# A two-layer convolution kernel: map loads on two DMA-issuing engines, another order on VectorE, and row scans on pairs of columns

**Profile.** How to read it: one execution, slowest core, us unless ns; L and a number is a source line. 1 busy time by engine, 2 the same in 40 slices (tenths; PEclk the granted TensorE clock), 3 DMA queues, 4 the chain that set the end, 5 groups by cost and what they waited for, 6 DMA issues and landing times. The chain is left out here.

```text
span 7246.6 us, 191824 instructions
## 1 busy us (share of the span) xinstructions
PE 5263.3 (73%) x72024; PEld 2056.3 (28%) x72024; DVE 6478.4 (89%) x6987; ACT 2760.0 (38%) x3334; POOL 3824.9 (53%) x4116
## 2 busy tenths in 40 slices
PE   0001777777777777777777777788888888888888
PEld 0000332223233332333333322233333333333333
DVE  9998888888888888888888878799999999999999
ACT  0000555555555555555555555222222222222222
POOL 0001788888888787888888878322222222222222
PEclk9999888888888888888888889899999999999999
DMA  9996677777777887778777788898888888888886
GB/s 410 425 426 259 207 252 244 244 249 247 240 254 244 246 257 232 259 251 259 252 253 257 254 240 246 319 330 308 308 307 307 311 286 308 311 311 309 309 309 221
DMA packets 524922, 2039.32 MB, mean 281 GB/s; under 512 B 159424, under 2 KB 159808, under 8 KB 393328
## 3 DMA queue, kind: packets, MB, share of 16 engines
q1 hardware_dynamic: 339568, 1359.62, 51.3%
q0 software_dynamic: 184832, 671.50, 30.1%
HBM read 1208.47 MB, written 822.28 MB: 280 GB/s over the span
## 5 line engine op out<-in xcount | busy, mean ns | idle before, releaser
L605 PE MATMUL banks<-win,wa 32*32 32x512 f32 x32768 | 2470.0, 683 | 581.7 <-DMA win<-maps 390.9
L768 POOL DMA_DIRECT2D out_y<-yt x1024 | 611.0, 603 | 2041.5 <-ACT yt L792 2008.4
L615 PE MATMUL banks<-xs,w_mix_now 32*32 32x512 f32 x8192 | 1326.6, 683 | 311.6 <-DVE gated L578 196.7
L792 ACT ACTIVATE yt<-banks,st 128x512 f32<-128x512 f32 x1024 | 648.4, 684 | 1984.1 <-PE banks L830 1913.0
L615 PE MATMUL banks<-gated,w_mix_now 32*32 32x512 f32 x8192 | 1283.0, 656 | 42.6 <-issue 42.3
L432 POOL TENSOR_TENSOR fs<-fs,xs 128x2048 f32<-128x2048 f32 x256 | 1160.3, 4532 | 188.2 <-DVE ups_rows L553 185.4
L422 POOL DMA_DIRECT2D win<-maps x2048 | 1038.4, 510 | 259.3 <-DMA maps<-max_rows 138.8
L605 PEld LDWEIGHTS banks<-win,wa 32*32 32x32 f32 x32768 | 879.7, 111 | 928.9 <-issue 880.9
L442 ACT ACTIVATE banks<-banks,vecs 128x1024 f32<-128x1024 f32 x512 | 557.1, 1088 | 1376.6 <-PE banks L605 1376.4
L569 DVE TENSOR_REDUCE pool_max<-xs 128x256 f32<-128x1024 f32 x512 | 599.9, 1213 | 343.8 <-DMA xs<-in_x 343.2
L518 DVE SCALAR_TENSOR_TENSOR fs<-banks,fs 128x1024 f32<-128x1024 f32 x512 | 623.7, 1218 | 179.3 <-ACT banks L442 173.2
(11 more groups left out here) (86 smaller groups left out, 6674.4 us busy)
## 6 DMA issues: line engine op xcount, KB each, us to landing
xa<-in_x SPq DMA_DIRECT2D x128, 2048.0 KB, 23.7
xs<-in_x POOLq DMA_DIRECT2D x256, 1024.0 KB, 11.2
x<-fs SPq DMA_DIRECT2D x256, 1024.0 KB, 5.1
ups<-ups_rows SPq DMA_DIRECT2D x256, 1024.0 KB, 8.6
xt<-x SPq DMA_DIRECT2D x256, 1024.0 KB, 8.3
up<-ups SPq DMA_DIRECT2D x128, 2048.0 KB, 11.6
out_y<-yt POOLq DMA_DIRECT2D x1024, 256.0 KB, 9.0
win<-maps POOLq DMA_DIRECT2D x2048, 64.0 KB, 5.3
```

Of the source, the lines that this page charges most:

```text
L605: last = pe.matmul(banks[lanes(a), 4 + 2 * e + g, :], wa[lanes(r), h, e, :], win[lanes(r), (u - ATTEND) % 2, place, SHIFTS * h:SHIFTS * h ...
L615: last = pe.matmul(banks[lanes(a), 2 * e + g, :], w_now[lanes(a), i, :], src[lanes(a), W * (2 * g + e):W * (2 * g + e + 1)], start=(i == 0 ...
L768: pool.dma_start(y_v[bass.ds(P * g + HALF * half, HALF), j, bass.ds((STRIP // 2) * tile + PAIRS * p, PAIRS)], yt[HALF * j:HALF * (j + 1), ...
L792: act.activation(yt[:, p % 2, half, t, :], psum[2 * (pair % 4) + half][:, 0:W], ACT.Identity, bias=st[:, 6 + half:7 + half]).then_inc(y_ou ...
```

**Starting point.**

| what | before |
|---|---|
| time, median of 3 runs (range) | 7270.93 us (7250.12 to 7278.2) |
| time of the profiled execution | 7248.11 us, its span 7246.6 us |
| stretch 1500 to 4400 us (second stage), 2900 us: busy | PE 2194.03, DVE 2405.67, ACT 1579.11, POOL 2401.57 us; granted clock 0.87; DMA share 0.78 |
| stretch 4700 to 7240 us (third stage), 2540 us: busy | PE 2245.09, DVE 2521.66, ACT 628.36, POOL 591.09 us; granted clock 1.00; DMA share 0.85 |
| second stage, 2000 to 4000 us: additions `fs<-fs,xs` on POOL | 134, so 14.9 us for a tile |
| there, DVE's `pool_max` waits for DMA `xs<-in_x` | 176.5 us |
| there, PE's attention matmuls wait for DMA `win<-maps` | 200.8 us |
| third stage, 5500 to 6500 us: scans in each direction on DVE | 97, so 10.3 us for a chunk of 4 rows |
| there, DVE's fills of odd columns, `right` and `left` | 1218 and 1220 ns each |
| median from issue to landing, `xs<-in_x` and `win<-maps` | 11.2 and 5.3 us |

**Task.**

```python
# layer 0 on xn = groupnorm(x), 16 groups
xb = xn.reshape(B, C, H//2, 2, W//2, 2)
gate = sigmoid((max(xb, (3, 5)) + mean(xb, (3, 5))) * mlp_w + 2 * mlp_b)
product = xb * gate (each 2x2 patch by its gate)
fs = conv1x1(concat([product, xn], 1), conv_w) + conv_b
maps = concat([max(fs, over channels), mean(fs, over channels)], 1)      # 2 maps per image
x1 = x + sigmoid(conv7x7(maps, convout_w, 'SAME') + convout_b) * fs
# layer 1 on v = groupnorm(x1), 16 groups
down, up = cummax(v, axis=2), cummax(v, axis=2, reverse=True)
right, left = cumulative maxima of v along a row, from the left and from the right
y = x1 + conv1x1(concat([v, the four maxima], 1), W) + b
```

**Change tried.** In the second stage SyncE issues half of the window loads (rows r = 0 and 1 of the window's four blocks), GpSimd the other half, each with semaphores of its own, and TensorE waits for both. The four stores of the mean map become one, with the means placed 8 partitions apart. On VectorE the upward maxima (SUMMED) move to the front of a body, ahead of the second product. In the third stage `duo` and `restart` go; each row has its own scan in each direction, which takes both columns of a pair as its two operands, and the downward maxima stand between the scans to the right.

```diff
--- before.py
+++ after.py
@@ -276,7 +276,9 @@
             x1_stored = [sem(f"x1_stored{u}") for u in range(UNROLL)]
             up_stored = [sem(f"up_stored{u}") for u in range(UPS)]
             maps_stored = [sem(f"maps_stored{u}") for u in range(2)]
             win_loaded = [sem(f"win_loaded{u}") for u in range(2)]
+            win_loaded_pool = [sem(f"win_loaded_pool{u}") for u in range(2)]
             (weights_loaded, biased, bias_set, cleared, w_scaled, x_pair_sums, pool_sums, pool_maxes, gate_ins, gates, gateds,
              convs_a, convs_b, fs_a, fs_b, reduced, means, maxes, means_out, maxes_out, atts_a, atts_b, sigs_a, sigs_b,
              products_a, products_b, x1s, up_rows, up_cleared, squares) = (s_[k] for k in names)
@@ -288,8 +290,10 @@

             POOLED, GATED, MIXED, MAPPED, WINDOW, ATTEND, ADDED, SUMMED = 0, 1, 2, 3, 5, 6, 7, 8
             W_SETUP = 4 * 2 + 1 + TAPS * SET
-            MAP_DMAS, WIN_DMAS = 16 * 2 * ROWS, 16 * 2 * SET
+            MAP_DMAS, WIN_DMAS = 16 * (1 + ROWS), 16 * SET
             MEAN_BANK, MAX_BANK = 2, 3
+
+            SPREAD = LANES // SET
             IMG_MAPS, ROW_MAPS = (H + STRIP) * 2 * W, 2 * W
             mix_half = [banks[:, 2 * e:2 * e + 2, :] for e in range(2)]
             att_half = [banks[:, 4 + 2 * e:6 + 2 * e, :] for e in range(2)]
@@ -342,15 +346,35 @@

                     def body(img, j, u):

+                        if got := stage(img, j, u, WINDOW):
+                            at, t, n = got
+                            k = (u - WINDOW) % 2
+
+                            if isinstance(n, int) and n == N - 1:
+                                sp.wait_ge(maps_stored[1], MAP_DMAS * (N // 2))
+                            else:
+                                sp.wait_ge(maps_stored[1 - k], MAP_DMAS * (uses(img, j, u - WINDOW + 1, 2) + 1))
+                            passed(sp, passed_sp)
+                            wait(sp, atts_b, n - 1)
+                            passed(sp, passed_sp)
+                            for r in range(SET // 2):
+                                (a, h), (a_next, h_next) = windows_of(r)
+                                first = maps[bass.ds(SET * at + a, 1), bass.ds(first_row(t) + 2 * h, TAPS + 1)]
+                                step = (a_next - a) * IMG_MAPS + 2 * (h_next - h) * ROW_MAPS
+                                rows = bass.AP(first.tensor, first.offset, [[W, 2 * (TAPS + 1)], [step, 2], [1, W]],
+                                               first.const_val, first.runtime_checks)
+                                for tap in range(SHIFTS):
+                                    sp.dma_start(win[LANES * r + tap:LANES * (r + 1):SHIFTS, k, :, HALO - tap:HALO - tap + W],
+                                                 rows).then_inc(win_loaded[k], 16)
+
                         if got := stage(img, j, u, MAPPED):
                             at, t, n = got
                             k = (u - MAPPED) % 2
                             images = bass.ds(SET * at, SET)
                             sp.wait_ge(means_out, n + 1)
                             passed(sp, passed_sp)
-                            for r in range(ROWS):
-                                sp.dma_start(maps[images, bass.ds(HALO + first_row(t) + r, 1), 1].rearrange("a r w -> (a r) w"),
-                                             mean_rows[LANES * r:LANES * r + SET, k, :]).then_inc(maps_stored[k], 16)
+                            sp.dma_start(maps[images, bass.ds(HALO + first_row(t), ROWS), 1].rearrange("a r w -> r a w"),
+                                         mean_rows[0:P:SPREAD, k, :]).then_inc(maps_stored[k], 16)

                         if got := stage(img, j, u, MAPPED):
                             at, t, n = got
@@ -412,7 +436,7 @@
                             else:
                                 pool.wait_ge(maps_stored[1 - k], MAP_DMAS * (uses(img, j, u - WINDOW + 1, 2) + 1))
                             wait(pool, atts_b, n - 1)
-                            for r in range(SET):
+                            for r in range(SET // 2, SET):
                                 (a, h), (a_next, h_next) = windows_of(r)
                                 first = maps[bass.ds(SET * at + a, 1), bass.ds(first_row(t) + 2 * h, TAPS + 1)]
                                 step = (a_next - a) * IMG_MAPS + 2 * (h_next - h) * ROW_MAPS
@@ -420,7 +444,7 @@
                                                first.const_val, first.runtime_checks)
                                 for tap in range(SHIFTS):
                                     pool.dma_start(win[LANES * r + tap:LANES * (r + 1):SHIFTS, k, :, HALO - tap:HALO - tap + W],
-                                                 rows).then_inc(win_loaded[k], 16)
+                                                 rows).then_inc(win_loaded_pool[k], 16)

                         if got := stage(img, j, u, ADDED):
                             _, _, n = got
@@ -504,7 +528,7 @@
                     dve.memset(row_mean[:, :], 0.0).then_inc(biased, 1)
                     dve.wait_ge(biased, 1)
                     for a in range(SET):
-                        dve.memset(row_mean[lanes(a), a:a + 1], 1.0 / LANES).then_inc(biased, 1)
+                        dve.memset(row_mean[lanes(a), SPREAD * a:SPREAD * a + 1], 1.0 / LANES).then_inc(biased, 1)
                     dve.wait_ge(weights_loaded, 16 * W_SETUP)
                     dve.wait_ge(bias_set, 1)
                     dve.tensor_scalar(bias_now[:, :], psum[0][:, 0:SETS], conv_bias, None, ALU.add).then_inc(biased, 1)
@@ -519,26 +543,6 @@
                                                  accum_out=x1_sums[:, e, bass.ds(n, 1)]).then_inc(products[e], 1)

                     def body(img, j, u):
-
-                        if got := stage(img, j, u, ATTEND + 1):
-                            product(got[2], 1, slot(u, ATTEND + 1))
-
-                        if got := stage(img, j, u, MAPPED):
-                            _, _, n = got
-                            dve.wait_ge(fs_a, n + 1)
-                            dve.wait_ge(fs_b, n + 1)
-                            wait(dve, maxes, n - 1)
-                            cols = map_cols[:, (u - MAPPED) % 2, :].rearrange("p (s k) -> p s k", k=WB)
-                            src = fs[:, slot(u, MAPPED), :].rearrange("p (s k c) -> p s k c", s=ROWS, c=LANES)
-                            dve.tensor_reduce(cols, src, AX_X, ALU.max, apply_transpose=True).then_inc(reduced, 1)
-
-                        if got := stage(img, j, u, GATED):
-                            _, _, n = got
-                            dve.wait_ge(pool_sums, n + 1)
-                            dve.wait_ge(pool_maxes, n + 1)
-                            wait(dve, gates, n)
-                            dve.scalar_tensor_tensor(gate_in[:, :, :], pool_sum[:, :, :], 0.25, pool_max[:, :, :],
-                                                     ALU.mult, ALU.add).then_inc(gate_ins, 1)

                         if got := stage(img, j, u, SUMMED):
                             at, t, n = got
@@ -551,11 +555,26 @@
                                 lower = ups_rows[:, v % UPS, r + 1, :] if r < ROWS - 1 else ups_rows[:, (v - 1) % UPS, 0, :]
                                 dve.wait_ge(up_rows, ROWS * n + ROWS - 1 - r)
                                 dve.tensor_tensor(dst, src, lower, ALU.max).then_inc(up_rows, 1)
-                            if isinstance(t, int) and t == NS - 1 and not (isinstance(img, int) and img >= SETS):
-
-                                dve.wait_ge(up_rows, ROWS * (n + 1))
-                                dve.wait_ge(up_stored[v % UPS], 16 * (uses(img, j, u - SUMMED, UPS) + 1) + 1)
-                                dve.memset(ups_rows[:, v % UPS, 0, :], LOWEST).then_inc(up_cleared, 1)
+
+                        if got := stage(img, j, u, ATTEND + 1):
+                            product(got[2], 1, slot(u, ATTEND + 1))
+
+                        if got := stage(img, j, u, MAPPED):
+                            _, _, n = got
+                            dve.wait_ge(fs_a, n + 1)
+                            dve.wait_ge(fs_b, n + 1)
+                            wait(dve, maxes, n - 1)
+                            cols = map_cols[:, (u - MAPPED) % 2, :].rearrange("p (s k) -> p s k", k=WB)
+                            src = fs[:, slot(u, MAPPED), :].rearrange("p (s k c) -> p s k c", s=ROWS, c=LANES)
+                            dve.tensor_reduce(cols, src, AX_X, ALU.max, apply_transpose=True).then_inc(reduced, 1)
+
+                        if got := stage(img, j, u, GATED):
+                            _, _, n = got
+                            dve.wait_ge(pool_sums, n + 1)
+                            dve.wait_ge(pool_maxes, n + 1)
+                            wait(dve, gates, n)
+                            dve.scalar_tensor_tensor(gate_in[:, :, :], pool_sum[:, :, :], 0.25, pool_max[:, :, :],
```

(100 more changed lines are left out.)

**Predicted.** GpSimd was taken to bound the second stage, with VectorE next, and VectorE the third. Savings of 390 us and 130 us, less some lost to transfers, made -500 us: 6770 us predicted, between 6630 and 6970 us.

**Outcome.** Faster: a run takes 1.4% less time than it did.

| what | before | after |
|---|---|---|
| time, median (range) | 7274.57 us (7250.12 to 7280.46) | 7164.17 us (7154.26 to 7167.37) |
| ratio after / before, 95% interval | | 0.9857, 0.9835 to 0.9878 |
| span of the profiled execution | 7246.6 us | 7152.7 us |
| second stage ends (VectorE's first sum of the third) | 4598.69 us | 4688.42 us |
| from there to the end of the span | 2647.9 us | 2464.3 us |

The kernel became 1.4% faster; about 7% was forecast. The third stage gave 184 us, more than the 130 us of the forecast. The second stage, for which 390 us less had been forecast, became 90 us longer.

The account below looks back on a forecast made before the run.

Parts of the forecast that it names:

- the 130 us of the forecast: Third stage: a chunk takes 9.8 us, 0.5 us less, which on 256 chunks gives -130 us.
- 390 us less had been forecast: Second stage: a tile takes 13.4 us, 1.5 us less, which on 256 tiles gives -390 us.
- GpSimd was said to set the pace of the second stage: Second stage: GpSimd's 12.8 us of work plus waits fill the 14.9 us tile; moving 2.1 us of loads leaves about 11.5.
- a ring like it, over the product: Second stage: product over addition and `xs` load (11.2 us to landing) to `pool_max`, a limit close to VectorE's.
- The wait of 0.93 us for the maxima: Second stage: GpSimd's wait for the upward maxima, most of which was to go.
- The upward maxima at the front were said to free the addition earlier: Second stage: maxima at the front of VectorE's body free GpSimd's addition earlier, removing most of its 0.93 us wait.
- VectorE was taken to need 12.4 us a tile, and the tile 13.4 us: Second stage: VectorE, 12.4 us a tile, is the next limit; with denser DMA a tile was taken at 13.4 us.
- Eight row scans at 4.9 us and no pairwise maximum: Third stage: eight scans at about 0.61 us replace 4.4 us of scans; the pairwise maximum, 1.15 us net, goes.
- the 0.15 us for the last fill's wait: Third stage: 0.15 us added to a chunk because the last fill stands right behind the scan that it needs.
- The rival, that two strided operands would halve a scan's speed: Third stage: scans run under half speed, 1.2 us a row, chunk 14.5 us, time about 7950 us; slower given 0.05.
- The loss to transfers that the forecast allowed for: Both stages: some of the -390 and -130 us is lost to transfers, leaving -500 us in sum.

**Why the prediction was wrong, and where it was right.**

The main cause of the measured outcome: the third stage's row scans saved 184 us (2647.9 to 2464.3 us), and the second stage's changes gave 90 us of that back, because the upward maxima at the front let VectorE's `gate_in` meet an addition on GpSimd and be held by it: 3.4 us for a tile on average instead of 0.67 us. With the third stage changed alone the ratio was 0.975, with everything changed 0.9857. With the new order but all window loads still on GpSimd the second stage ended 202 us later than before; the split took 112 us of that off again. With the new order and `gate_in` moved out of the addition's way the stage was 96 us shorter than in the kernel after, which is 6 us below the kernel before.

- **GpSimd was said to set the pace of the second stage, so that 2.1 us less to issue would shorten a tile: wrong.** With the loads split but VectorE's old order kept, the stage ended at 4593 us instead of 4599 us, and GpSimd's wait for the upward maxima grew from 116 to 499 us in 2700 us. GpSimd stood in a ring with VectorE: its addition waited for the upward maxima, the next `xs` load came behind the addition, and VectorE's pooling waited for that load, 236 us before and 244 us with the split. Followed in the kernel before, one round of that ring took 29.8 us for two tiles, 14.9 us each, without a window load in it. The forecast named a ring like it, over the product, as a limit close behind and did not add it up. By its own table GpSimd and VectorE were equally busy, 2401.57 and 2405.67 of 2900 us, and neither was full; the items that it put into GpSimd's tile come to 14.57 of 14.9 us. The wait of 0.93 us for the maxima was read as a loss to remove, not as the sign of the ring.
- **The upward maxima at the front were said to free the addition earlier: true, and this is what did the harm.** The forecast asked when the addition could start and not what it would then run beside. The old wait for the maxima had kept it off `gate_in`. After the change, in all but one of the 241 tiles in which `gate_in` started while the addition ran, it ended 0.54 to 0.57 us after the addition. When `gate_in` was replaced, in the same place, by a reduction that reads one SBUF tensor, it took 0.64 us beside the same addition, and the stage fell by 215 us in a single run. The Trainium skill, "SBUF — State Buffer", section "Who interferes with whom", states that a DVE instruction with two SBUF inputs contends with a GpSimd instruction that reads SBUF, that this contention is an exclusive lock, and that issue order decides which of the two blocks. The trace agrees: `gate_in`, issued second, took 3.1 us with two inputs and 0.64 us with one.
- **VectorE was taken to need 12.4 us a tile, and the tile 13.4 us: mis-sized.** Held time counts as busy, and VectorE stood at 2652 of 2700 us, 15.1 us a tile. With `gate_in` moved away from the addition the tiles mostly came 13.8 to 14.2 us apart, not far above the forecast, but once in eight tiles, at the turn of the loop, the gap was 20.0 us on average. Such a gap, 17.2 us on average, was in the 14.9 us from which the forecast started, and nothing was set aside for it. With 16 tiles in a turn instead of 8 the ratio went from 0.9721 to 0.9519. What is left of the 480 us between forecast and measurement in the second stage is not told apart: with `gate_in` moved, the upward maxima met GpSimd's sums in their turn (834 ns each instead of 711 ns), VectorE waited 144 us in 2700 us for the gate on ScalarE, and TensorE waited 508.5 us for `map_cols`, against 1.6 us in the kernel before.
- **Eight row scans at 4.9 us and no pairwise maximum were to shorten a chunk by 0.5 us: right in kind, too small.** A chunk went from 10.21 to 9.47 us, 0.74 us on 256 chunks, 189 us. The chunk before had been taken at 10.3 us, 0.1 us too long, the 0.15 us for the last fill's wait was 0.03 us, and a row scan moved VectorE on by 0.60 us, where 0.61 us had been estimated. The rival, that two strided operands would halve a scan's speed, did not occur. The loss to transfers that the forecast allowed for did not show here: VectorE was busy for 2418.58 of 2450 us and waited for no transfer in them, although the DMA share rose from 0.85 to 0.91.

**What to carry to other kernels.**

A wait that looks like lost time may keep two engines apart. Before an operation is moved or a wait loosened, list what will run beside it, and look for VectorE operations with two SBUF inputs under GpSimd operations that read SBUF. An engine that is nearly full and also waits can be one link of a ring: add the ring up from the rows, or take work away from the engine and see whether its wait grows by as much.

**What was not expected of the hardware.**

- The hold is total: `gate_in` typically lasted 3.17 us in the kernel after, against 0.65 us in the kernel before, and once 6.26 us, when it ended 0.56 us after the GpSimd operation that followed the addition. Beside the same addition VectorE's `map_cols` reduction kept its 2.31 us and, in the run with one input, its product with one input in PSUM its 1.21 us.
- It works in the other direction too: with `gate_in` moved, GpSimd's `pool_sum` took 1.49 us instead of 1.03 us when it started 0.09 us after the upward maxima.
- Scans pay little for being cut: a scan of 1028 elements moved VectorE on by 2.20 to 2.21 us and one of 256 by about 0.60 us, so four short ones cost about 0.2 us more than the long one.
- A turn of the second stage's loop let TensorE stand for 7.74 us with no releaser in the profile, in the kernel with `gate_in` moved.
